# A mixture-of-experts layer on one core: blocks of 512 rows, then blocks of 128 rows, in place of blocks of 256

### What is the reference?

```python
x = x + attention_and_fft(xn) + ffn(xn)              # x: (4, 2048, 512), 8192 tokens; xn = layernorm(x)

# the part that the change touches: E, K = (64, 8), hidden size H = 256, C = 512
topk_idx, w = _route(xf, router_w, e_bias)           # 8 of 64 experts for each token
fe = topk_idx.reshape(-1)
order = jnp.argsort(fe, stable=True)
tok = order // K
sorted_x = xf[tok]                                   # 65536 rows of 512
group_sizes = jnp.bincount(fe, length=E)
g = jax.lax.ragged_dot(sorted_x, gate_w, group_sizes)
u = jax.lax.ragged_dot(sorted_x, up_w, group_sizes)
h = jax.nn.silu(g) * u
o = jax.lax.ragged_dot(h, down_w, group_sizes)
o = o * w.reshape(-1)[order][:, None]
routed = jnp.zeros_like(xf).at[tok].add(o)
```

### What does the change do?

Each expert's rows now start at a new tile of 128 slots. All full groups of four tiles are run first, as blocks of 512 rows (`long`); then the zero to three tiles left of each expert, as blocks of one tile (`short`). A long block keeps the weights stationary and moves 512 rows. A short block keeps the 128 rows stationary and moves 256 columns of the weights, so its gated product comes out with rows on partitions; TensorE then transposes it (`turn_hidden`) for the down product. Both runs have a loop of their own with a fixed largest number of turns. The stage before computes two tables, with some 25 small VectorE operations in place of a few. Within a long block a scatter-add of tile `i` waits for that of tile `i - 2` to land. Core of the diff:

```diff
-RB = 256
-RT = RB // P
-SLOTS_USED = TOK * TOPK
-NBLK = -(-(SLOTS_USED // RB + EXPERTS - 1) // 2) * 2
-NSLOT = NBLK * RB
-NCOL = NSLOT // P
+LONG = 4
+TILES = TOK * TOPK // P + EXPERTS - 1
+MIN_LONG = -(-(TOK * TOPK // P - (LONG - 1) * EXPERTS) // LONG)
+MAX_LONG = -(-(TILES // LONG) // 2) * 2
+MIN_SHORT = 6
+MAX_SHORT = (LONG - 1) * EXPERTS
+NCOL = TILES + 2 * LONG + 1
+NSLOT = NCOL * P
...
+            do(dve.tensor_tensor(bcmp, bcmp, spread(n_short), ALU.mult))
+            do(dve.tensor_reduce(bsum[:, 1, :], bcmp, AX, ALU.add))
+            do(dve.scalar_tensor_tensor(bsum[:, 1, :], bidx[:, :], float(LONG), bsum[:, 1, :], ALU.mult, ALU.add))
+            do(dve.tensor_tensor(bcmp, spread(to_short), ahead, ALU.is_le))
+            do(dve.tensor_reduce(bsum[:, 2, :], bcmp, AX, ALU.add))
+            do(dve.tensor_tensor(n_short, to_short, n_short, ALU.subtract))
...
+class Run:
+
+
+    def __init__(self, sem, tag, tiles, table, used_at, least, most, prev=None):
+        self.tiles, self.rows = tiles, tiles * P
+        self.fills = max(1, tiles * DC // 4)
+        self.halves = HID // P * self.rows // 512 or 1
+        self.table, self.used_at, self.least, self.most, self.prev = table, used_at, least, most, prev
...
+        long = Run(sem, "long", LONG, 0, 0, MIN_LONG, MAX_LONG)
+        short = Run(sem, "short", 1, 4 * P, 2, MIN_SHORT, MAX_SHORT, long)
...
+        def all_steps(eng, run, step):
+
+            last = last_pair(eng, run)
+            step(0, 0, 0)
+            step(1, 1, 0)
+            step(2, 0, 1)
+            with eng.Fori(1, run.most // 2 - 1) as i:
+                with eng.If(i < last):
+                    step(i * 2 + 1, 1, i)
+                    step(i * 2 + 2, 0, i + 1)
+            return last
...
+            def gather(run, b, s):
+                free(pool, held, run, lambda r: r.t_filled, lambda r: r.fills, b, lasts)
+                col = column(pool, run, b)
+                pool.tensor_copy(ix[s][:, 0:run.tiles], ids[:, bass.ds(col, run.tiles), 0]).then_inc(run.ix_ready, 1)
+                hold(pool, run.ix_ready, b + 1, passed)
+                for i in range(run.tiles):
                     pool.indirect_dma_start(xg[s][:, i, :], None, t["xn"],
                                             bass.IndirectOffsetOnAxis(ap=ix[s][:, i:i + 1], axis=0))\
-                        .then_inc(gathered[s], 16)
-
...
+            def landed(run, b, s, i):
+
+                if run is short:
+                    if isinstance(b, int) and b < 2:
+                        hold(pool, long.added[s], over(long, lasts[long], 32, 0), passed)
+                    else:
+                        hold(pool, short.added[s], (b - s) * 8, passed)
+                elif not isinstance(b, int) or b or i > 1:
+                    hold(pool, long.added[i % 2], b * 32 + i // 2 * 16, passed)
+
+            def add_rows(run, b, s):
+                hold(pool, run.y_emptied, (b + 1) * run.tiles, passed)
+                if run is short:
+                    landed(run, b, s, 0)
+                col = column(pool, run, b)
+                pool.tensor_copy(ox[s][:, 0:run.tiles], ids[:, bass.ds(col, run.tiles), 0]).then_inc(run.ox_ready, 1)
+                hold(pool, run.ox_ready, b + 1, passed)
+                for i in range(run.tiles):
+                    if run is long:
+                        landed(run, b, s, i)
+                    a = i % 2 if run is long else s
+                    pool.indirect_dma_start(t[f"base{a}"], bass.IndirectOffsetOnAxis(ap=ox[s][:, i:i + 1], axis=0),
...
+            def run_all(run):
+                lasts[run] = last_pair(pool, run)
+                befores[run] = pair_before(pool, run)
+                for b in range(3):
+                    if run is long or b:
+                        gather(run, b + 1, (b + 1) % 2)
+                    if run.prev:
+                        drain(run.prev, b)
+                for b in range(2):
+                    gather(run, b + 4, b)
+                    add_rows(run, b, b)
+                with pool.Fori(2, run.most // 2 - 1) as i:
+                    with pool.If(i < lasts[run]):
+                        gather(run, i * 2 + 2, 0)
+                        add_rows(run, i * 2 - 2, 0)
+                        gather(run, i * 2 + 3, 1)
+                        add_rows(run, i * 2 - 1, 1)
...
+            def split_gu(run, b, s, turn):
+                act.wait_ge(run.gu_in[s], turn * 32 + 32)
+                free(act, just, run, lambda r: r.u_filled, lambda r: r.halves, b, lasts)
+                act.copy(wgu_hi[s][:, :], wgu[s][:, :]).then_inc(run.gu_hi_ready, 1)
...
+            def one(run, now, following, earlier):
+
+                b, s, turn = now
+                fills = 0
+                if following:
+                    after, nb, ns, nturn = following
+                    fills = after.fills
+                    split_gu(after, nb, ns, nturn)
+                if run is short and earlier[0] is short:
+                    split_h(*earlier, 0)
+                if following:
+                    split_x(after, nb, ns, 0)
+                if run is long:
+                    split_d(run, b, s, turn)
+                for i in range(run.halves):
+                    sigmoid(run, b, s, i)
+                    if i + 1 < fills:
+                        split_x(after, nb, ns, i + 1)
+                for i in range(run.halves + 1, fills):
+                    split_x(after, nb, ns, i)
+                if run is short:
+                    split_d(run, b, s, turn)
+                else:
+                    for i in range(run.halves):
+                        split_h(run, b, s, i)
+                if earlier:
+                    y_out(*earlier)
...
+            def one_long(b, s, following):
+                after, nb, ns = following
+                split_gu(after, nb, ns)
+                split_x(after, nb, ns, 0)
+                split_d(long, b, s)
+                for i in range(long.halves):
+                    gate(long, b, s, i)
+                    if i + 1 < after.fills:
+                        split_x(after, nb, ns, i + 1)
+                for i in range(long.halves):
+                    up(long, b, s, i)
+                    if long.halves + i + 1 < after.fills:
+                        split_x(after, nb, ns, long.halves + i + 1)
+                    split_h(long, b, s, i)
+
+            def one_short(b, s, following):
+                if not isinstance(b, int) or b:
+                    split_h(short, b - 1, 1 - s, 0)
+                if following:
+                    split_gu(*following)
+                    split_x(*following, 0)
+                gate(short, b, s, 0)
+                up(short, b, s, 0)
+                split_d(short, b, s)
...
+            def gate_up(run, b, s, kind, i):
+                dst, sem_of, filled = ((ps_g, lambda r: r.g_emptied, run.g_filled),
+                                       (ps_u, lambda r: r.h_ready, run.u_filled))[kind]
+                if kind == 0 and i == 0:
+                    pe.wait_ge(run.gu_lo_ready, b + 1)
+                    pe.wait_ge(run.xT_lo_ready, (b + 1) * run.fills)
+                bank_free(pe, run, sem_of, lambda r: r.halves, b, i, lasts)
                 for k in range(DC):
-                    if k % 2 == 0 and not first:
-                        pe.wait_ge(xT_lo_ready, b * 2 - 1 + k // 2)
-                    for i in range(RT):
-                        o = k % 2 * RB + i * P
-                        last = pe.transpose(ps_t[k // 2][:, o:o + P], xg[s][:, i, k * P:(k + 1) * P], ident[:, :])
-                    if k % 2:
-                        last.then_inc(t_filled, 1)
-
-            def gate_up(b, s):
-                pe.wait_ge(gu_lo_ready, b + 1)
-                pe.wait_ge(xT_lo_ready, b * 2 + 2)
-                for kind, (dst, free, filled) in enumerate(((ps_g, g_emptied, g_filled), (ps_u, h_ready, u_filled))):
-                    pe.wait_ge(free, b + 1)
+                    w0, x0 = (kind * DC + k) * HID, k * run.rows
+                    for n, (w, x) in enumerate(((wgu_hi, xT_hi), (wgu_lo, xT_hi), (wgu_hi, xT_lo))):
+                        rows_ = x[s][:, x0:x0 + run.rows]
+                        if run is long:
+                            last = pe.matmul(dst[i][:, :], w[s][:, w0 + i * P:w0 + (i + 1) * P], rows_,
+                                             start=k == 0 and n == 0, stop=k == DC - 1 and n == 2)
+                        else:
+                            last = pe.matmul(dst[s][:, 0:HID], rows_, w[s][:, w0:w0 + HID],
+                                             start=k == 0 and n == 0, stop=k == DC - 1 and n == 2)
+                last.then_inc(filled, 1)
+
+            def turn_hidden(b, s):
+                pe.wait_ge(short.h_ready, b + 1)
+                if not isinstance(b, int) or b >= 2:
+                    pe.wait_ge(short.h_lo_ready, b - 1)
+                for h in range(HC):
+                    o = 512 - HID + h * P
```

(235 more changed lines are left out.)

303 lines of the change are left out of this document (123 added, 180 removed).

### What did one profiled run look like?

How to read it: one execution, slowest core, us unless ns; L and a number is a source line. 1 busy time by engine, 2 the same in 40 slices (tenths; PEclk the granted TensorE clock), 3 DMA queues, 4 the chain that set the end, 5 groups by cost and what they waited for, 6 DMA issues and landing times. The chain is left out here.

```text
span 5725.1 us, 104729 instructions
## 1 busy us (share of the span) xinstructions
PE 5506.7 (96%) x33840; PEld 4605.5 (80%) x33840; DVE 3624.8 (63%) x7040; ACT 2581.5 (45%) x3737; POOL 2908.1 (51%) x2620
## 2 busy tenths in 40 slices
PE   8999979999999999999899999999999999999799
PEld 7888866666666666666799999999999999999686
DVE  5544436666667666555566666666666666666556
ACT  2222223333333333333566666666666666666410
POOL 2111112444455445311577777777777777777414
PEclk9999989999999999999899999999999999999899
DMA  6555454344444343432667667677788667676648
GB/s 213 179 182 181 169 149 127 110 120 121 114 134 125 113 126 113 126 111 80 137 123 154 129 133 169 133 154 154 171 207 181 132 129 159 134 153 112 133 168 285
DMA packets 478110, 836.20 MB, mean 146 GB/s; under 512 B 54273, under 2 KB 159490, under 8 KB 475251
## 3 DMA queue, kind: packets, MB, share of 16 engines
q1 hardware_dynamic: 337011, 541.90, 29.7%
q0 software_dynamic: 140928, 292.13, 28.7%
HBM read 501.55 MB, written 332.30 MB: 146 GB/s over the span
## 5 line engine op out<-in xcount | busy, mean ns | idle before, releaser
L1544 POOL DMA_INDIRECT mid_base<-e_rows,e_ox x556 | 1185.5, 2132 | 362.1 <-POOL e_ox L1539 262.3
L1652 DVE TENSOR_TENSOR e_wgu_lo<-e_wgu,e_wgu_hi 128x2048 fp32r<-128x2048 f32 x278 | 637.4, 2293 | 813.9 <-ACT e_wgu_hi L1576 813.9
L1532 POOL DMA_INDIRECT e_xg<-mid_xn,e_ix x556 | 619.4, 1114 | 340.3 <-POOL e_ix L1529 230.2
L1589 ACT CAST e_xT_hi<-e_ps_t 128x512 fp32r<-128x512 f32 x556 | 298.9, 590 | 962.5 <-PE e_ps_t L1717 962.5
L1730 PE MATMUL e_ps_g<-e_xT_hi,e_wgu_hi 128*128 128x256 f32 x2224 | 653.6, 294 | 12.6 <-issue 12.6
L1730 PE MATMUL e_ps_g<-e_xT_lo,e_wgu_hi 128*128 128x256 f32 x2224 | 630.5, 283 | 0.0
L1730 PE MATMUL e_ps_g<-e_xT_hi,e_wgu_lo 128*128 128x256 f32 x2224 | 630.3, 283 | 0.0
L1730 PE MATMUL e_ps_u<-e_xT_hi,e_wgu_hi 128*128 128x256 f32 x2224 | 629.8, 283 | 0.0
L1730 PE MATMUL e_ps_u<-e_xT_hi,e_wgu_lo 128*128 128x256 f32 x2224 | 629.8, 283 | 0.0
L1730 PE MATMUL e_ps_u<-e_xT_lo,e_wgu_hi 128*128 128x256 f32 x2224 | 629.8, 283 | 0.0
L933 POOL DMA_INDIRECT mid_ids<-b_pairs,b_cell x512 | 515.4, 1007 | 148.9 <-issue 147.1
(11 more groups left out here) (241 smaller groups left out, 13528.9 us busy)
## 6 DMA issues: line engine op xcount, KB each, us to landing
b_q<-mid_q_hi SPq DMA_DIRECT2D x128, 256.0 KB, 4.0
b_xT_hi<-mid_xT_hi SPq DMA_DIRECT2D x32, 1024.0 KB
b_xT_lo<-mid_xT_lo SPq DMA_DIRECT2D x32, 1024.0 KB
mid_base<-b_x SPq DMA_DIRECT2D x32, 1024.0 KB, 6.6
c_cell<-mid_base SPq DMA_DIRECT2D x128, 256.0 KB, 5.4
e_wgu<-in_gate_w SPq DMA_DIRECT2D x62, 512.0 KB, 5.6
e_wgu<-in_up_w SPq DMA_DIRECT2D x62, 512.0 KB, 7.0
e_wd<-in_down_w SPq DMA_DIRECT2D x62, 512.0 KB, 5.2
```

Of the source, the lines that this page charges most:

```text
L1532: pool.indirect_dma_start(xg[s][:, i, :], None, t["xn"], bass.IndirectOffsetOnAxis(ap=ix[s][:, i:i + 1], axis=0))\
L1544: pool.indirect_dma_start(t[f"base{i}"], bass.IndirectOffsetOnAxis(ap=ox[s][:, i:i + 1], axis=0), rows[s][:, i, :], None, compute_op=ALU.a ...
L1589: act.copy(xT_hi[s][:, i * DC // 2 * RB:(i + 1) * DC // 2 * RB], ps_t[i][:, :]).then_inc(xT_hi_ready, 1)
L1652: dve.tensor_tensor(wgu_lo[s][:, :], wgu[s][:, :], wgu_hi[s][:, :].bitcast(F32), ALU.subtract)\
```

### How fast was the old version?

| | |
|---|---|
| median of 3 runs (lowest to highest) | 5724.73 us (5723.09 to 5727.48) |
| the profiled execution: its time, its span | 5726.83 us, 5725.1 us |
| TensorE busy over the span | 5506.7 us (96%) |
| `stage_e`, first load of its constants to last result row on ScalarE | about 2728 to 5399 us |
| blocks of 256 rows run in `stage_e` | 278 |
| loads of each of an expert's three weight matrices | 62 |
| 3500 to 4500 us, busy: PE, DVE, ACT, POOL | 988.20, 684.70, 630.80, 722.45 us |
| the same stretch: blocks, granted clock, DMA busy share | 105, 1.00, 0.76 |
| 2700 to 5450 us: share of 16 DMA engines, gathers and scatter-adds | 59.2%, 291.58 MB |
| the same: all other transfers | 11.9%, 112.51 MB |

### Faster or slower?

Slower: a run takes 1.2% more time than it did.

The kernel after takes 5796.3 us (median of 6 runs, 5791.64 to 5799.38), the kernel before 5725.4 us: 1.0123 times as long (95% interval 1.011 to 1.0136), 71 us slower. The profiled execution of after has a span of 5786.5 us, that of before 5725.1 us.

A forecast was written before the change was run, and what follows sets the result against it. TensorE was taken to set the experts' stage's time before the change. Forecast: 119 x 18.2 + 58 x 6.9 + 48 + 8 = 2622 us against 2657, 35 us less: 5690 us, between 5610 and 5780 us 8 times in 10.

The forecast's parts named there:

- A long block costs 18.2 us on TensorE: Experts' stage, long blocks: 48 + 24 matmuls of 512 columns, 16.5 us, and 16 transposes, 1.6 us; 19.0 us for two old blocks.
- Padding falls: Experts' stage: 278 blocks hold 71168 slots for 65536 rows; an estimated 533 tiles, as 119 long and 58 short blocks.
- A short block takes 6.9 us: Short loop: TensorE needs 4.9 us but does not set the pace; GpSimd with index copies and waits some 6.7 us.
- Skipped turns cost 48 us: Loops of the experts' stage: about 79 turns skipped, 67 in the short loop, some 48 us; before, about 20, 12.6 us.
- Longer filling and the computing of the tables: Experts' stage: 8 us added to the sum for longer filling and the tables.
- The strongest other way: Experts' stage: 75 short blocks at about 8 us, 115 long, ending at about 5780 us; slower by over 0.2%: chance 0.28.

### Why was the prediction wrong?

The forecast was 5690 us, between 5610 and 5780 us, and faster with a chance of 0.64. The kernel takes 5796.3 us and is 71 us slower than before.

**The main cause** is two costs in the experts' stage, both of them time in which TensorE waits. First, a short block's gate and up weights arrive late, since SyncE starts their load only after it has waited for the split of another matrix; with only the order of the two loads changed, the kernel took 5722.3 us, 74 us less. Second, the short loop is built for 94 turns and 24 are used; the 70 that are skipped stand on the path. With the loop built for 25 turns the kernel took 5745.3 us, 51 us less. With both it took 5665.4 us, 60 us less than before the change.

Step by step:

- **A long block costs 18.2 us on TensorE, against 19.0 us for the two blocks that it replaces.** Nearly right: 18.4 us over 1000 us of trace, with TensorE busy for 994.6 of them. Moving 512 rows instead of 256 gains little, as matmuls start 0.12 us apart with 256 columns and 0.23 us apart with 512; that is 0.01 us for each 512 columns, not for each 256, as the forecast had it. Small as the miss of 0.2 us is, over 120 blocks it takes 24 us of a forecast gain of 35 us.
- **Padding falls from 556 tiles to an estimated 533, as 119 long and 58 short blocks.** Right for the tiles (532), near for the split (120 and 52). It was estimated from 62 weight loads for 278 blocks, taken to mean that only some 40 experts have rows; no run counts them.
- **A short block takes 6.9 us.** This is the step that failed: 8.5 us in the trace. The forecast took about the largest of each engine's work for one block: 6.7 us for GpSimd, and 2.9 us for the rows and 4.6 us for the weights on the DMA engines, 7.5 us for a block that loads. Those prices were near (in 290 us of short blocks the rows took 31.7% of the DMA engines' time for 34 blocks, 2.7 us each, and the weights 48.7% for 30 loads, 4.7 us each). It left out that the raw buffer is loaded, landed on, split and freed in a chain, and that SyncE serves that chain in program order. In one turn the buffer of the raw gate and up weights stood free for 5.65 us before its next load began, and the data were in use 7.5 us after the issue; two blocks took 18.4 us. With gate and up loaded first, a short block took 6.85 us. So the forecast's rate could be reached, and the kernel did not reach it. That it comes so near to 6.9 us is in part luck: with no loads for short blocks at all a block took 6.9 us with GpSimd hardly ever waiting for others, but a gather cost GpSimd 2.17 us there, where the forecast had 1.1 us. From the end of the last long block (4960.9 us) to the start of the skipped turns (5401.5 us) 51 short blocks took 441 us, 89 us more than at the forecast's rate. Some 13 us of that are the handover, in which TensorE waited for two gathers that GpSimd issued late, behind the long blocks' scatter-adds.
- **Skipped turns cost 48 us.** Right in kind, too small: 51.5 us ahead of the last short block and 8.3 us ahead of the last long one, 60 us, against 12.6 us before. A turn of the short loop costs 0.74 us to skip (51 us for 69 turns), one of the old loop 0.60 us (12.6 us for 21). The Trainium skill, "Runtime: NRT & Kernel Launch", section "Instruction fetch mechanics", says that a taken branch beyond the current window forces a fetch before execution goes on. A cost of 0.74 us for a turn that does nothing would fit it, but no run here shows what the time goes into.
- **Longer filling and the computing of the tables, 8 us.** Only some 3 us: the stage's first transpose starts at 2742.0 us, where it started at 2742.5 us, so the longer computing of the tables cost nothing that the trace shows.
- **The strongest other way: 75 short blocks at about 8 us and 115 long ones, since weight loads, gathers and scatter-adds meet, 5780 us.** The side came true and the rate nearly (8.5 us), the reason did not. It was also added up wrongly: 115 blocks of 18.2 us, 75 of 8 us and 56 us for the rest make 2749 us, 92 us more than before, which is about 5817 us and outside the stated range. The DMA engines were busy for 0.80 of the short stretch, and the same traffic ran at 280 instead of 223 GB/s once the loads were issued earlier.

The balance from the traces: from TensorE's first transpose to its last matmul the stage took 2656 us before and takes 2721 us now, 65 us more, where the forecast's sum had 2622 us. Against the kernel before, the long blocks gain about 74 us (240 blocks of 9.51 us against 120 of 18.4 us). The other 38 old blocks, 361 us, became 441 us for 51 short ones and 10 us for the last, a loss of 90 us. Skipping costs 47 us more, and filling some 3 us. Against the forecast's terms, the long blocks with their filling took 45 us more (2211 against 2166 us), the short ones 51 us more (451 against 400 us), although there are 52 of them and not 58, and skipping 12 us more.

So the failed step is the largest miss, but not the whole of it. With the load order changed, 51 short blocks took 368 us, 16 us more than at 6.9 us each, and the kernel was only level with the one before (5722.3 us), not faster by 35 us.

### What carries over to other kernels?

When a block gets smaller but its weights do not, the weight path becomes a chain: sum it in time (free, issue, land, split, free) and not engine by engine, and look at what the issuing queue waits for between two loads, as a free buffer may stand behind another buffer's wait. Splitting one loop of data-dependent length in two adds the worst cases of both, and the surplus turns are paid on the path; bound them, or count them by a row of the old kernel. A forecast of a rate from busy times is at best a floor: ask which order of instructions lets the kernel reach it.

### What did the runs show of the hardware that was not expected?

- Removing all weight loads from the short blocks gained no more (75 us) than issuing them earlier (74 us). Without the loads, GpSimd's work and its waits for its own copies fill the 6.9 us of a block, with the DMA engines busy for 0.43 of the time. With the loads issued earlier, the DMA engines are busy for 0.95 of the time and GpSimd for 205 of 290 us, with 58 us more of waits for its own copies; no run tells which of the two holds the pace there.
- GpSimd's issue takes longer while VectorE subtracts one SBUF tile from another. In the run without short loads, a gather that ran beside such a split took 2.71 us; in the run with the changed load order, one that ended before it began took 1.03 us. Timelines of the first and of the second:

```profile
5168.16 2.28 DVE L1803 TENSOR_TENSOR e_wgu_lo<-e_wgu,e_wgu_hi 128x2048 fp32r<-128x2048 f32 x1
5168.64 2.71 POOL L1621 DMA_INDIRECT e_xg<-mid_xn,e_ix  x1 [0.86 <-POOL e_ix L1618]
```

```profile
5172.61 1.03 POOL L1641 DMA_INDIRECT e_xg<-mid_xn,e_ix  x1 [0.87 <-ACT e_rows L1767]
...
5174.28 2.28 DVE L1823 TENSOR_TENSOR e_wgu_lo<-e_wgu,e_wgu_hi 128x2048 fp32r<-128x2048 f32 x1
5174.54 1.07 ACT L1733 CAST e_wd_hi<-e_wd 128x1024 fp32r<-128x1024 f32 x1
5174.64 3.38 POOL L1666 DMA_INDIRECT mid_base<-e_rows,e_ox  x1 [0.80 <-POOL e_ox L1660]
```

  The scatter-add in the last line, beside the split, took 3.38 us, where the median of all of them in the kernel after is 1.58 us. These rows are typical: without short loads, between 5010 and 5395 us, the 32 gathers that began within a split of gate and up took 2.59 to 2.89 us, and the 7 with no split beside them 1.03 us. The Trainium skill, "SBUF — State Buffer", section "SBUF: two separate sides", says that a VectorE operation with two SBUF inputs and a GpSimd operation that reads SBUF take a shared port pair in turns. These rows agree, as a gather and a scatter-add read their row numbers from SBUF, with some 1.7 us more for each. A smaller block has as many of these splits as a large one: a gather took 1.07 us on average among the long blocks and 1.40 us among the short ones.
- In the short stretch, where TensorE is busy for 200 of 290 us, its granted clock is 0.92 on average, against 1.00 among the long blocks. In the block below TensorE stands idle for 1.99 us; afterwards the granted clock is 0.50 from 5089.5 to 5092 us, the level of 1.2 GHz, and matmuls of 256 columns start 0.21 to 0.22 us apart. From 5092.5 us it is 1.00, and they start 0.12 us apart. Timeline of the kernel after:

```profile
5088.61 0.44 PE L1907 MATMUL e_ps_g<-e_ident,e_hT 128*128 128x128 f32 x2 [1.99 <-DVE e_hT L1820]
...
5091.07 0.42 PE L1897 MATMUL e_ps_g<-e_wgu_lo,e_xT_hi 128*128 128x256 f32 x1
5091.29 0.42 PE L1897 MATMUL e_ps_g<-e_wgu_hi,e_xT_lo 128*128 128x256 f32 x1
...
5093.00 0.28 PE L1897 MATMUL e_ps_u<-e_wgu_hi,e_xT_hi 128*128 128x256 f32 x1
5093.12 0.28 PE L1897 MATMUL e_ps_u<-e_wgu_lo,e_xT_hi 128*128 128x256 f32 x1
```
